# Scores two units ahead, values by key parts, no f32 norm passes on GpSimd, and an experts' stage in finer pieces

## The diff under test

- Attention: scores run two units ahead of values.
- K and V are made in turn for each part of 512 tokens. In layer 1 VectorE takes half of the transposed tiles.
- GpSimd's norm passes are gone. The residual is kept in another form, and the scale is applied with the row (b2, b_proj) by VectorE; the norm ahead of the experts is done by ScalarE. The spill of the residual starts after the first half of the FFN.
- The shared expert's weights are cast to bf16 in DRAM ahead of time, then loaded by SyncE's queue in pieces of 1 MB, half as large in columns as before. One piece stands between every two blocks.
- Slot rows have two buffers (XSL), y four (YB).

```diff
             scores(0)
+            scores(1)
             for i in range(len(UNITS)):
-                if i + 1 < len(UNITS):
-                    scores(i + 1)
+                if i + 2 < len(UNITS):
+                    scores(i + 2)
                 values(i)
...
-        VG = [(h, tt) for h in range(2) for tt in range(16)]
+        VG = [(h, w * 4 + t) for w in range(NT) for h in range(2) for t in range(4)]
...
-        def pe_v(E, l):
-            E.wait_ge(w_v.sem, w_v.at(l))
-            for j, (h, tt) in enumerate(VG):
+        def pe_v(E, l, w):
+            if w == 0:
+                E.wait_ge(w_v.sem, w_v.at(l))
+            for j in range(w * 8, w * 8 + 8):
+                h, tt = VG[j]
...
+        def pool_cast_shared(E):
+            E.wait_ge(cv_d.sem, cv_d.n)
+            E.dma_start(out=K.wsgu[:, :], in_=dram["ws_gu"]).then_inc(cv_s.sem, cv_s.tick("s", 16))
+            E.dma_start(out=K.wsd[:, :], in_=dram["ws_d"]).then_inc(cv_s.sem, cv_s.tick("s", 16))
...
-        def pool_proj0(E):
+        def pool_add_rows(E):
             E.wait_ge(ld_p0.sem, ld_p0.at("r"))
-            for i in range(NTT + 3):
-                if i < NTT:
-                    E.wait_ge(ld_r[i // 4].sem, ld_r[i // 4].at(0))
-                    E.tensor_tensor(XR(i), XR(i), BBA[:, :], ALU.add).then_inc(pj_b.sem, pj_b.tick(i))
-                if i >= 3:
-                    pool_norm(E, "p0", i - 3, BBB[:, :])
+            for i in range(NTT):
+                E.wait_ge(ld_r[i // 4].sem, ld_r[i // 4].at(0))
+                E.tensor_tensor(XR(i), XR(i), BBA[:, :], ALU.add).then_inc(pj_b.sem, pj_b.tick(i))
...
+        def dve_scaled(E, th, dh):
+            E.wait_ge(ld_b2.sem, ld_b2.at(th, dh))
+            for t in range(8):
+                tt = th * 8 + t
+                x = XR(tt)[:, dh * TQ:(dh + 1) * TQ]
+                E.wait_ge(ln_a.sem, ln_a.at("p0", "nb", tt))
+                E.scalar_tensor_tensor(x, x, lm("p0", tt, 2), B2H, ALU.mult, ALU.add).then_inc(
+                    f2_v.sem, f2_v.tick(("scaled", th, dh, t)))
+
         def dve_ffn2(E, th, dh, t):
             tt = th * 8 + t
             x = XR(tt)[:, dh * TQ:(dh + 1) * TQ]
             E.wait_ge(f2_pe.sem, f2_pe.at(th, dh, t))
-            E.wait_ge(ln_p.sem, ln_p.at("p0", "xr", tt))
+            E.wait_ge(f2_v.sem, f2_v.at("scaled", th, dh, t))
...
-        def sp_spill(E):
-            for w in range(NT):
-                E.wait_ge(ln_p.sem, ln_p.at("f", "xr", w * 4 + 3))
-                E.dma_start(out=rows4(K.xsp, w), in_=tiles4(XR4(w))).then_inc(sp_r[w].sem, sp_r[w].tick("s", 16))
+                if tt % 2:
+                    bank[turn_bank_f(tt)] = (ln_2, ("f", tt))
+
+        def sp_spill(E, w):
+            E.wait_ge(f2_v.sem, f2_v.at(w // 2, 1, (w % 2) * 4 + 3))
+            E.dma_start(out=rows4(K.xsp, w), in_=tiles4(XR4(w))).then_inc(sp_r[w].sem, sp_r[w].tick("s", 16))
+
+        def dve_take(E, tt):
+            E.wait_ge(ln_t.sem, ln_t.at("f", tt))
+            E.tensor_copy(xb_tile(tt), ps_bf(turn_bank_f(tt)).rearrange("p (c t) -> p c t", c=NC)).then_inc(
+                ln_2.sem, ln_2.tick(("f", tt)))
...
-        def pool_lnf(E, tt):
-            if tt == 0:
-                E.wait_ge(ld_bc.sem, ld_bc.at("r"))
-            pool_norm(E, "f", tt, BBC[:, :])
...
+        def dve_scaled1(E, i):
+            E.wait_ge(ld_bp.sem, ld_bp.at("r"))
+            E.wait_ge(ld_r[i // 4].sem, ld_r[i // 4].at(1))
+            E.scalar_tensor_tensor(XR(i), XR(i), lm("f", i, 2), BPR[:, :], ALU.mult, ALU.add).then_inc(
+                pj_b.sem, pj_b.tick(("scaled", i)))
...
-        def pool_lnp1(E):
-            for i in range(NTT):
-                pool_norm(E, "p1", i)
+
+        def act_rows1(E, tt):
+            E.activation(XR(tt), XR(tt), AF.Identity, scale=lm("p1", tt, 2), bias=lm("p1", tt, 3)).then_inc(
+                ln_a.sem, ln_a.tick(("p1", "xr", tt)))
...
-            out = [("A", 0, 0), ("A", 0, 1)]
-            for s in (("A", 0, 2), ("A", 0, 3), ("B", 0, 0), ("B", 0, 1), ("A", 1, 0), ("A", 1, 1), ("A", 1, 2), ("A", 1, 3)):
-                out += [("blk", j, 0) for j in itertools.islice(blocks, 4)] + [s]
-            return out + [("B", 1, 0), ("B", 1, 1)]
+            out = [("A", 0, q) for q in range(4)]
+            rest = [("A", 0, q) for q in range(4, 8)] + [("B", 0, q) for q in range(4)] + [("A", 1, q) for q in range(7)]
+            for s in rest:
+                out += [("blk", j, 0) for j in itertools.islice(blocks, 2)] + [s]
+            out += [("blk", j, 0) for j in blocks]
+            return out + [("A", 1, 7)] + [("B", 1, q) for q in range(4)]
...
+            if k < 4:
+                return SWP[k]
+            if s[:2] == ("B", 1):
+                return (SWP[3], SWZ, SWP[0], SWP[3])[s[2]]
+            return SWP[0]
...
+        def sp_shared(E, s):
             kind, th, q = s
-            dst, up = sw_place(s)
-            sem = w_shared(s)
-            if kind == "A":
-                E.dma_start(out=dst.rearrange("p (c n) -> p c n", c=NC),
-                            in_=dram["ws_g"].rearrange("(c p) n -> p c n", p=128)[:, :, q * TQ:(q + 1) * TQ]).then_inc(
-                    sem.sem, sem.tick(s, 16))
-                E.dma_start(out=up.rearrange("p (c n) -> p c n", c=NC),
-                            in_=dram["ws_u"].rearrange("(c p) n -> p c n", p=128)[:, :, q * TQ:(q + 1) * TQ]).then_inc(
-                    sem.sem, sem.tick(s, 16))
-            else:
-                E.dma_start(out=dst.rearrange("p (f n) -> p f n", f=16),
-                            in_=dram["ws_d"].rearrange("(f p) n -> p f n", p=128)[:, :, q * TQ:(q + 1) * TQ]).then_inc(
-                    sem.sem, sem.tick(s, 16))
+            k = SHARED.index(s)
+            if k == 0:
+                E.wait_ge(cv_s.sem, cv_s.at("s"))
+            elif k == 3:
+
+                E.wait_ge(pj_pe.sem, pj_pe.at(1, NTT - 1))
+            elif s in (("B", 1, 0), ("B", 1, 1)):
+                E.wait_ge(ex_d.sem, ex_d.at(NB - 1, 3))
+            elif s == ("B", 1, 2):
+                sh_end(E, ("A", 1, 7))
+            elif s == ("B", 1, 3):
+                sh_end(E, ("B", 1, 0))
+            elif k == 4:
+                sh_end(E, SHARED[0])
+            elif k > 4:
+                sh_end(E, SHARED[k - 1])
+            src = K.wsgu if kind == "A" else K.wsd
+            E.dma_start(out=sw_place(s)[:, :], in_=src[q * 128:(q + 1) * 128, :]).then_inc(
+                w_shared(s).sem, w_shared(s).tick(s, 16))
...
-                    i = E.matmul(PS[b][:, :], HS[:, f * 1024 + t * 128:f * 1024 + (t + 1) * 128],
-                                 w[:, f * TQ:(f + 1) * TQ], start=f == 0, stop=f == 15)
+                        E.wait_ge(h_v.sem, h_v.at("A", th, f // 2, (f % 2) * 2 + 1))
+                    i = E.matmul(PS[b][:, 0:256], HS[:, f * 1024 + t * 128:f * 1024 + (t + 1) * 128],
+                                 w[:, f * 256:(f + 1) * 256], start=f == 0, stop=f == 15)
...
+            elif j == 1:
+
+                sh_end(E, ("A", 0, 1))
             else:
-                E.wait_ge(ex_t.sem, ex_t.at(j - 1, 1))
-            E.dma_start(out=XSL[:, :].rearrange("p (t d) -> p t d", t=2),
+                E.wait_ge(ex_t.sem, ex_t.at(j - 2, 1))
+            E.dma_start(out=XSL[j % 2][:, :].rearrange("p (t d) -> p t d", t=2),
                         in_=K.xs[j * SB:(j + 1) * SB, :].rearrange("(t p) d -> p t d", p=128)).then_inc(
-                xs_l.sem, xs_l.tick(j, 16))
+                xs_l[j % 2].sem, xs_l[j % 2].tick(j, 16))
...
-            E.wait_ge(ys_w[0].sem, ys_w[0].at(*y_ahead(j, g)))
-            E.activation(YB[:, 0:TQ], PS[4][:, :], AF.Copy).then_inc(ex_ya.sem, ex_ya.tick((j, g)))
+            E.wait_ge(ys_w[g].sem, ys_w[g].at(j - 1))
+            E.activation(YB[g][:, :], PS[4][:, :], AF.Copy).then_inc(ex_ya.sem, ex_ya.tick((j, g)))
...
-            E.dma_start(out=K.ys[r:r + 128, dh * TQ:(dh + 1) * TQ], in_=half(YB, dh)).then_inc(
-                ys_w[dh].sem, ys_w[dh].tick((j, g), 16))
+            E.dma_start(out=K.ys[r:r + 128, dh * TQ:(dh + 1) * TQ], in_=YB[g][:, :]).then_inc(ys_w[g].sem, ys_w[g].tick(j, 16))
...
+        def sp_moe(E):
+            att_last(E, 1)
+            for s in SHARED[:4]:
+                sp_shared(E, s)
+            sp_slot_rows(E, 0)
+            sp_shared(E, SHARED[4])
+            sp_slot_rows(E, 1)
+            for s in SEQ[4:]:
                 if s[0] == "blk":
                     j = s[1]
-                    if j + 2 < NB:
-                        pool_gather_gu(E, j + 2)
-                    if j + 1 < NB:
-                        pool_gather_d(E, j + 1)
+                    if 0 < j < NB - 1:
+                        sp_slot_rows(E, j + 1)
+                    for g in range(4):
+                        sp_y_write(E, j, g)
                 else:
-                    if s[0] == "A":
-                        E.wait_ge(h_u.sem, h_u.at(*s, 7))
-                    else:
```

(89 more changed lines are left out.)

255 lines of the change are left out of this document (131 added, 124 removed).

## The program it belongs to

```python
def _layernorm(x, axis=-1, eps=1e-5): ...            # (x - mean) / sqrt(var + eps)

# L0 attention: 16 heads of 64, 2048 tokens, causal
h_in = layer_norm(x, ln1_g, ln1_b)
q, k, v = split(h_in @ in_w.T)
k = (1.0 - s) * k + s * k_prev                         # s = sigmoid(smear), k_prev = k one key earlier
a = softmax(q @ k.T * 64**-0.5 + slopes * j + causal)
out = layer_norm(a @ v @ out_w.T, ln2_g, ln2_b)
# L0 ffn: 1024 -> 4096 -> 1024
hidden = x @ W1 + b1
act = relu(hidden + quantum_phase * w_imag * sin(theta + hidden * 0.1) * 0.1);  y = act @ W2 + b2
# L1 attention: lora_linear(x) = x @ w + b + 2 * (x @ la @ lb), rank 16
q, k, v = split(lora_linear(x));  k, v = fake_quant(k), fake_quant(v)   # round, clip to 0..255
out = lora_linear(softmax(causal(q @ k.T / 8)) @ v)
# L1 ffn: 16 experts of 512, top 2, and a shared expert of 2048
gates = softmax(xt @ Wg.T);  scores, inds = top_k(gates, 2);  scores /= sum(scores)
y_e = (silu(xt @ We_gate[e].T) * (xt @ We_up[e].T)) @ We_down[e].T
y = sum over the 2 chosen e of scores * y_e
y = y + sigmoid(xt @ Wsg.T) * ((silu(xt @ Ws_gate.T) * (xt @ Ws_up.T)) @ Ws_down.T)

# x: [8, 2048, 1024] f32
x = _layernorm(x + L0_attn(x));  x = _layernorm(x + L0_ffn(x))
x = _layernorm(x + L1_attn(x));  x = _layernorm(x + L1_ffn(x))
```

## The kernel as it stood

| what | before |
|---|---|
| time, median of 3 runs (range) | 3179.26 us (3176.7 to 3278.36) |
| the profiled execution: its time; its span | 3162.23 us; 3160.7 us |
| spans of the 8 cores | 3142.2 to 3160.7 us |
| busy: PE, DVE, ACT, POOL | 2540.5, 1292.3, 1397.6, 512.1 us |
| chain by engine | PE 55%, DMA 13%, ACT 12%, DVE 9%, issue 6%, POOL 1% |
| GpSimd's norm passes (L443) | 36 of 128x1024 f32, 4074 ns each |
| PE busy at 330 to 780 us (attention of layer 0) | 385.01 of 450 us, clock 0.97 |
| PE busy at 1600 to 2040 us (attention of layer 1) | 339.26 of 440 us, clock 0.95 |
| PE busy at 2700 to 3050 us (blocks, second part) | 276.87 of 350 us, clock 0.90 |

### One profiled run, no edit

How to read it: one execution, slowest core, us unless ns; L and a number is a source line. 1 busy time by engine, 2 the same in 40 slices (tenths; PEclk the granted TensorE clock), 3 DMA queues, 4 the chain that set the end, 5 groups by cost and what they waited for, 6 DMA issues and landing times.

```text
span 3160.7 us, 42788 instructions; the slowest of 8 cores (3142.2 to 3160.7 us)
## 1 busy us (share of the span) xinstructions
PE 2540.5 (80%) x14596; PEld 1143.2 (36%) x14596; DVE 1292.3 (41%) x1864; ACT 1397.6 (44%) x2066; POOL 512.1 (16%) x324
## 2 busy tenths in 40 slices
PE   2798988886579999969987877695787778767885
PEld 1343332222234444423322222232454445444542
DVE  3536543225977077154664432252121112111237
ACT  4624677883367067065246778632111111111213
POOL 0000000004950000471000000056000000010131
PEclk9899999998889999989988999997998889888998
DMA  7988700004024554457873000204765756776687
GB/s 188 239 117 145 107 15 28 1 1 87 1 39 70 79 80 80 90 127 127 147 101 54 1 28 1 54 4 141 217 191 197 217 171 168 244 206 173 186 227 240
DMA packets 135359, 362.52 MB, mean 115 GB/s; under 512 B 10704, under 2 KB 68304, under 8 KB 125680
## 3 DMA queue, kind: packets, MB, share of 16 engines
q0 software_dynamic: 87968, 249.28, 39.0%
q1 hardware_dynamic: 45856, 109.24, 10.2%
q10 hardware_dynamic: 1328, 1.26, 0.1%
HBM read 411.89 MB, written 124.26 MB: 170 GB/s over the span
## 4 chain that ended last, share of the span: by engine, by line
PE 55%; DMA 13%; ACT 12%; DVE 9%; issue 6%; POOL 1%; another core or an unknown queue 1%; ACTq 1%; SPq 0%; DVEq 0%; POOLq 0%
PE ps L1251 7%; PE ps L1693 6%; DMA XSL<-x_by_slot 6%; PE ps L1267 6%; ACT PT L1021 5%; ACT PT L1016 5%; DMA y_by_slot<-YB 4%; PE ps L962 4%; PE ps L895 4%; PE ps L645 4%; PE ps L939 3%; PE ps L627 3%; PE ps L1839 3%; PE ps L969 2%; PE ps L1813 2%
## 5 line engine op out<-in xcount | busy, mean ns | idle before, releaser
L1016 ACT ACTIVATE PT<-ps,BIASC 128x512 bf16<-128x512 f32 (+3 forms) x640 | 355.6, 621 | 139.0 <-PE ps L949 67.0
L1021 ACT ACTIVATE PT<-ps,BIAP,KVC 128x1024 bf16<-128x1024 f32 (+1 forms) x320 | 332.2, 1073 | 124.0 <-PE ps L949 69.2
L962 PE MATMUL ps<-PT,ARV 128*64 128x512 bf16 (+3 forms) x1280 | 244.8, 371 | 155.2 <-ACT PT L1021 87.9
L1813 PE MATMUL ps<-XTS,WGU 128*128 128x256 bf16 x1984 | 240.8, 284 | 39.5 <-ACT SG L1707 31.8
L1707 ACT ACTIVATE SG<-ps 128x256 bf16<-128x256 f32 (+1 forms) x188 | 84.2, 456 | 404.5 <-PE ps L1813 187.4
L969 PE MATMUL ps<-PT,CONES 128*64 128x512 bf16 (+3 forms) x1280 | 240.3, 357 | 0.7
L939 PE MATMUL ps<-QW,ARK 64*128 64x512 bf16 (+3 forms) x1280 | 233.3, 361 | 2.6 <-DVE AUXR L1061 2.6
L1813 PEld LDWEIGHTS ps<-XTS,WGU 128*128 128x128 bf16 x1984 | 200.2, 102 | 81.6 <-issue 45.9
L1251 PE MATMUL ps<-XB,WBF 128*128 128x512 bf16 x1024 | 223.2, 381 | 1.2 <-DVE FR L1319 1.2
L1267 PE MATMUL ps<-WBF,HID 128*128 128x512 bf16 x1024 | 221.3, 379 | 0.0
L1113 DVE RECIPROCAL LC<-LC 128x512 f32<-128x512 f32 x64 | 214.6, 3353 | 6.6
(11 more groups left out here) (245 smaller groups left out, 3773.8 us busy)
## 6 DMA issues: line engine op xcount, KB each, us to landing
we_gu_bf<-we_gu POOLq DMA_DIRECT2D x16, 2048.0 KB, 19.1
WBF<-w_ff POOLq DMA_DIRECT2D x32, 1024.0 KB, 8.1
y_by_slot<-YB SPq DMA_DIRECT2D x124, 256.0 KB
we_d_bf<-we_d POOLq DMA_DIRECT2D x16, 1024.0 KB, 9.7
x_by_slot<-ZERO SPq DMA_DIRECT2D x1, 15872.0 KB, 56.2
XSL<-x_by_slot SPq DMA_DIRECT2D x31, 512.0 KB
WBKV<-w_qkv POOLq DMA_DIRECT2D x4, 2048.0 KB, 24.9
SW<-ws_g POOLq DMA_DIRECT2D x7, 1024.0 KB, 11.2
```

The costliest lines, as they stand in the source:

```text
L962: o = E.matmul(PS[4][hi * 64:hi * 64 + 64, f:TQ], ARV[:, kt * D + h * DH:kt * D + (h + 1) * DH], pt(i, hi)[:, f:TQ], start=kt == 0, stop=k ...
L1016: E.activation(pt(i, hi)[:, f:TQ], PS[b0 + hi][:, f:TQ], AF.Exp, scale=0.125, bias=BIASC[:, k:k + 1]).then_inc(at_e.sem, at_e.tick((l, i)))
L1021: E.activation(both(i)[:, :, f:TQ], PSALL[:, b0 * TQ:(b0 + 2) * TQ].rearrange("p (h q) -> p h q", h=2)[:, :, f:TQ], AF.Exp, scale=KVC[:, 4 ...
L1813: i = E.matmul(PS[b + k][:, 0:SB], WGU[:, o:o + 128], XTS[:, c * SB:(c + 1) * SB], start=c == 0, stop=c == NC - 1)
```

## A guess before measuring

The prediction took TensorE with gaps in it to set the end where the change acts. It summed 160+70+45+30+20-25 = 300 us, so 2880 us, took 2890, and gave 2785 to 3010 us, 8 times in 10.

## Measured

Change in run time: -6.0%.

The changed kernel takes 2999.84 us (median of 4, 2990.32 to 3125.15) against 3192.78 us (median of 4, 3176.70 to 3278.36) for the kernel before. The ratio is 0.940, with a 95% interval of 0.931 to 0.950. The forecast was 2890 us, within 2785 to 3010. The longest time of each kernel is left out of the ratio, and an execution of 3217.99 us out of the experiment with one buffer for slot rows: in the changed kernel's longest and in that one, cores 4 to 7 ran at a granted clock of 0.83 to 0.90, where the others had 0.93 to 0.94.

The account below looks back on a forecast made before the run.

Parts of the forecast that it names:

- Attention, forecast 70: Attention: scores two units ahead keep ScalarE in work during q projections; about half of the 88 and 44 us waits, 70 us.
- Experts' stage, forecast 160: Experts' stage: 110 us of slot-row waits gone, 30 us from a steadier clock, 20 us from shared weights loaded earlier.
- 110 of waits for slot rows: Experts' stage: of TensorE's 126 us of waits for slot rows, 110 us go through the second XSL and four YB buffers.
- 30 of a steadier clock: Experts' stage: TensorE, at a granted clock of 0.88 before, gains 30 us more from a steadier clock.
- 20 of shared weights loaded earlier: Experts' stage: shared weights that are loaded earlier give 20 us more.
- that circle: Experts' stage: the chain's circle of slot rows loaded and y written, 6% and 4% of the span.
- the way to the other side: Rival: experts' waits are transport, GpSimd's passes become VectorE's, attention stays bound by exponentials; 20 us gains, 25 additions: 3185 us.
- First projection, forecast 45: First projection: without GpSimd's norm passes VectorE's own operations shorten too, 45 us.
- After the FFN, forecast 30: After the FFN: GpSimd's norm and the 6.7 us spill, ahead of layer 1's weights, move before the FFN's end, 30 us.
- Values by key parts: First norm: values interleaved by key part fill its gaps, 20 us.
- Additions: Added cost: VectorE's scaled passes, and shared-out matmuls of 256 columns that use TensorE a little less well, minus 25 us.

## Afterwards

### Why the prediction came out as it did

The direction was right, and the time lay inside the range near its slow end: 193 us gained where 290 were forecast. The main causes of the measured outcome are two: scores issued two units ahead (77 us, shown by undoing it) and an experts' stage 92 us shorter, of which four y buffers in place of two make 36 (with two again the stage took 865 us, not 829) and the new way of loading shared weights 17 to 48, by what else is undone.

**Attention, forecast 70, measured 77: the size right, the reason in part.** The order of issue did it: with scores one unit ahead again, and nothing else undone, the two attention stages went back from 487 and 445 us to 518 and 490, those of before. ScalarE's own time hardly changed (356 and 332 us busy before, 353 and 322 after), as forecast, and its idle time ahead of the exponentials fell from 139 and 124 us to 111 and 84. The reason given was that ScalarE keeps work while TensorE does a q projection. In the trace before, 47 of the 132 us of waits for exponentials come within three units of a q projection or of its norm; the other 85 us are 206 waits of some 0.4 us at ordinary units. After the change 33 and 26 us of the two kinds are left, so four fifths of what went were short waits at ordinary units, and the size, "about half" of the waits, was an estimate without working that came out well.

**Experts' stage, forecast 160 (110 of waits for slot rows, 30 of a steadier clock, 20 of shared weights loaded earlier), measured 92 with the tail.** The step that failed: "The second XSL and the four YB buffers open that circle: y is issued at once, so the next rows are asked for earlier". The y writes are issued at once, but the slot rows of a block still come after all four of them in SyncE's queue, 7 us of expert matmuls before their transposes are due, while the transfer mostly takes 8 to 12 us. TensorE waited 126 us for slot rows before and 118 after, on the slowest cores; the forecast took 110 of these as gone. In the median of the cores these waits even rose, from 67 to 111 us: the 126 us, read from one core, were the most that any core had. Behind four y writes that go out together the rows took 10 to 11 us to land; with two y buffers again they took 5 to 6, and the waits for them were 37 us. What went was another wait, that for ScalarE's silu, 71 us before in the median and 0 after. With one XSL buffer in place of two the stage was no longer than with two. With the load moved ahead of the y writes, which is what two buffers allow, these waits were gone and the kernel took 2919.75 us. So what the prediction named as the way to the other side, that slot rows stand behind y writes in one queue, was half of the truth, and it was a matter of order: it could have been read from the order of issue in the diff.

The 30 us of a steadier clock came out nearly: from the first expert matmul to the last down matmul TensorE was busy for 602 us after, with one more piece of 13.8 us, and for 612 before, so some 24 us less for the same work (an estimate from these three figures), at a granted clock of 0.91 to 0.94 in place of 0.88 to 0.89. The rest of the stage's gain is idle time, 179 us before and 116 after.

Step by step, what made the 92 us: four y buffers 36 us (with two, ScalarE and VectorE wait again for y to land and hold up the silu, for which TensorE then waits 68 us); shared weights in bf16, cast ahead of time and loaded by SyncE's queue, 17 us (with the loads that cast back in GpSimd's queue, slot rows took 11 to 20 us); the finer order and the second XSL buffer 7 us, hardly above chance. That leaves 32 us that no single step gives back, and the parts act on one another's waits. With y buffers, XSL buffer and order put back together the stage took 873 us, still 48 less than before. So the new way of loading, and what else remains in that run, is worth 48 us while the evictions wait for y, and 17 us when they don't; that the 32 us lie there follows from these runs, the mechanism is not shown. The expected 20 us from shared weights loaded earlier, ahead of the blocks, did not come: the first pieces took 79.7 us before and 83.6 after, and on no core does TensorE wait there for shared weights; on the slowest cores it waits 16.7 + 12.4 us before and 18.4 + 12.9 us after, around the routing.

**First projection, forecast 45, measured 15.** The premise was right and the size wrong. VectorE's scale-and-add takes 3.44 us beside a GpSimd pass and 1.28 us alone. The timeline of the changed kernel, core 5, where GpSimd's last adds end (start, us, instruction):

```profile
753.44 10.23 POOL L1216 TENSOR_TENSOR XRB<-XRB,BBA 128x1024 f32<-128x1024 f32 x4
...
755.72 3.44 DVE L1207 SCALAR_TENSOR_TENSOR XRA<-TLN,LNM,XRA 128x1024 f32<-128x1024 f32 x1
...
762.46 1.28 DVE L1199 SCALAR_TENSOR_TENSOR TLN<-ps,LNM,GLN 128x1024 f32<-128x1024 f32 x1
...
763.85 1.28 DVE L1207 SCALAR_TENSOR_TENSOR XRA<-TLN,LNM,XRA 128x1024 f32<-128x1024 f32 x1
...
764.77 4.58 PE L1167 MATMUL ps<-WBP,XB 128*128 128x512 bf16 x16
```

The Trainium skill, "SBUF — State Buffer", section "Who interferes with whom", says that a VectorE instruction with two SBUF inputs contends with a GpSimd instruction that reads SBUF. The trace agrees: L1207 reads two tiles of SBUF and is slowed, L1199 reads one and PSUM and takes the same 1.28 us beside GpSimd's passes as alone. But two things kept the gain small. GpSimd's adds of the row still fall into the first tiles, since that row is loaded only when attention ends. And once they are over the stage is bound by a ring through the engines: two tiles in some 15 us, in the chain of the same execution (start, us, what):

```profile
779.93 5.43 PE ps L1167 x16
...
793.31 1.00 ACT XB L454
...
794.57 1.01 PE ps L448 x8
795.58 4.45 PE ps L1167 x16
```

The next such turn of the matmuls starts at 810.24, so four tiles take 30.3 us, 7.6 us a tile against 9.5 before. TensorE's granted clock stays low there, 0.83 at 760 to 800 us and 0.77 at 800 to 853, where it worked 25 of 40 and 28 of 53 us; every other group of 16 matmuls took 3.62 us, the ones between 4.6 to 5.8. The stages of the changed kernel, core 5, by window (length; busy us and instructions of PE, PEld, DVE, ACT and POOL; granted clock, DMA share, GB/s):

```profile
715.00:760.00 45.00, 27.14 (x112) 11.63 (x112) 35.67 (x38) 6.03 (x18) 39.81 (x18) 0.80 0.64 115
760.00:800.00 40.00, 25.22 (x120) 11.89 (x120) 28.68 (x48) 17.40 (x34) 3.67 (x2) 0.83 0.00 1
800.00:853.00 53.00, 28.00 (x153) 14.46 (x153) 37.73 (x61) 23.99 (x44) 0.00 (x0) 0.77 0.00 1
```

**After the FFN, forecast 30, measured nothing there, and 6 in K and V of layer 1.** The forecast took the chain through GpSimd's norm and the spill as time that the start of layer 1 would gain. That the chain passes through GpSimd's norm and the spill was true and no proof of a gap: a chain names one of several paths that end together. Between the FFN's last matmul and the first K matmul lay 23.5 us before and 23.9 after, filled with the transposes of eight tiles, which wait for VectorE and ScalarE, and neither the spill nor the weights' load shows among TensorE's waits there. Which part of the change made the 6 us of K and V (173.3 to 167.7), no run tells.

**Values by key parts, to fill gaps of the first norm, forecast 20, measured 1.** From 40 to 221 us TensorE waits 45.5 us for ScalarE's norm before and 45.4 after. The next part's norm stands behind the values' evictions in the programs of ScalarE and VectorE, and starts later by about as much as the values took: the chain passes the third part's first take (L582 before, L576 after) at 94.9 us before and 109.7 after, and the fourth's at 126.5 and 154.4.

**Additions (VectorE's scaled passes, shared-out matmuls of 256 columns), forecast 25, measured next to nothing.** Shared-out matmuls of 256 columns took 13.99 us for 128, those of 512 columns in shared-hidden pieces 13.83 us for 64, the same work; the FFN with VectorE's new passes took 443.0 us against 444.8, and the second projection 118.2 against 117.3. These passes ran while VectorE had time to spare.

In all: 70+160+45+30+20-25 = 300 was added up (290 forecast) and 77+92+15+6+1 = 191 found, with -3 for the rest. That the time still lay in the range, 10 us from its slow end, owes something to luck: only attention and the clock came out near, and the additions cost nothing where 25 us had been set aside.

### What to carry to other kernels

A second buffer moves nothing by itself: look at where its load stands in the queue's program, behind which waits, and how long before its use it is issued; here the buffer was free a whole block earlier than the load was asked for, and moving one line was worth some 70 us. A wait read on the slowest core is that core's: here it was 126 us of slot rows there and 67 in the median, so look at the others before pricing it. When two engines hand a unit to and fro, let the producer run two units ahead; in this kernel that cost no memory and gave 77 us. A chain that passes through an operation says that it was late, not that TensorE stood still for it, so check the stage's idle time before counting it.

### What the runs showed that was not expected

Attention of layer 0 became bound by TensorE, and its clock then decided the length. Core 0 and core 3 of the changed kernel, 225 to 700 us, columns as above:

```profile
225.00:700.00 475.00, 453.21 (x2951) 146.99 (x2948) 196.79 (x187) 339.54 (x616) 7.54 (x15) 0.92 0.61 86
...
225.00:700.00 475.00, 448.20 (x3072) 149.06 (x3070) 202.78 (x189) 357.30 (x648) 7.54 (x15) 0.97 0.60 86
```

TensorE is busy for 95% and 94% of the stretch, and yet the mean granted clock is 0.92 on one and 0.97 on the other, with full speed at 2.4 GHz and the lower level at 1.2; the stage took 497.4 and 478.2 us. Before the change every core showed 0.98 (busy 448 to 454 of 515 us) and the stage took 516.8 to 519.0 us. So the gain in this stage, 31 us in the median, lies between 20 and 40 us by core. Of 350 to 500 us, core 0 spent 144.51 us busy at a granted clock of 0.90, and core 3 144.06 us at 0.99. On all eight cores TensorE stands idle once for 1.67 us at 386 to 394 us, waiting for an exponential, and on seven of them the clock falls right after. How long it stays low differs: 30.7 us on cores 0, 1, 2 and 5, 3.4 or 6.8 us on cores 3, 4 and 7. Core 0 and core 3 while it is low:

```profile
396.65:427.30 30.65, 30.65 (x140) 7.82 (x138) 10.89 (x9) 16.65 (x31) 1.14 (x3) 0.50 0.81 117
...
388.50:391.90 3.40, 3.40 (x18) 0.80 (x16) 0.31 (x1) 2.41 (x5) 0.50 (x1) 0.50 0.85 101
```

TensorE is busy throughout in both, so a TensorE that counts as busy can still be held at the lower level. Why that lasted nine times as long on one core as on the other, no run here tells.
